# Eight buffers for gathered expert rows, with six weight-panel loads and sixteen roundings moved

## What was changed

`xg` gets eight buffers and moves from the place of `xn` into the region of `Wr` above the expert staging buffers. Panels 16 and up lie under it or behind it, so only eight raw loads (panels 0 to 15) are issued during the blocks, and fourteen instead of eight come after them. ScalarE rounds panels 8 to 15 behind the blocks, and 16 to 27 in threes behind the first four Gelus of the first hidden layer of group 0. GpSimd rounds panels 28 to 43 after issuing the gathers of group 1, and no longer before them.

```diff
-NRAW = 14
+NRAW = 8
 DVE_PAN = 8
+NXG = 8
@@
         ES = put("ES", [P, NES, EXP_COLS])
+        xg = put("xg", [P, NXG, D])
@@
-        xg = nc.alloc_sbuf_tensor_at("xg", [P, 4, D], F32, offset=xn_off)
@@
             for i in range(NBLK):
-                if i >= 4:
-                    eng.wait_ge(b_tx, i - 3)
-                eng.indirect_dma_start(out=xg[:, i % 4, :], out_offset=None, in_=xb_dram,
+                if i >= NXG:
+                    eng.wait_ge(b_tx, i - NXG + 1)
+                eng.indirect_dma_start(out=xg[:, i % NXG, :], out_offset=None, in_=xb_dram,
                                        in_offset=bass.IndirectOffsetOnAxis(ap=perm[:, i:i + 1], axis=0)
-                                       ).then_inc(dma_xg[i % 4], 16)
+                                       ).then_inc(dma_xg[i % NXG], 16)
@@
-            for w in range(NPAN - LATE, NPAN):
-                raw_there(eng, w)
-                to, raw = panel(w)
-                eng.tensor_copy(to, raw).then_inc(pool_late, 1)
+            def round_late():
+                for w in range(NPAN - LATE, NPAN):
+                    raw_there(eng, w)
+                    to, raw = panel(w)
+                    eng.tensor_copy(to, raw).then_inc(pool_late, 1)
+
             for g in range(NG - 1):
                 gather_rows(g + 1)
+                if g == 0:
+                    round_late()
@@
-            for w in range(DVE_PAN, NPAN - LATE):
-                raw_there(eng, w)
-                to, raw = panel(w)
-                eng.activation(to, raw, ACT.Copy).then_inc(act_pan, 1)
+            def round_panels(first, end):
+                for w in range(first, end):
+                    raw_there(eng, w)
+                    to, raw = panel(w)
+                    eng.activation(to, raw, ACT.Copy).then_inc(act_pan, 1)
+
+            round_panels(DVE_PAN, 2 * NRAW)
@@
                         eng.activation(sg[:, (8 * layer + m) % 3, :], bank[m % 4][:, :], ACT.Gelu,
                                        scale=colv[:, c + m:c + m + 1]).then_inc(f_act[m], 1)
+                        if g == 0 and layer == 1 and m < 4:
+                            round_panels(2 * NRAW + 3 * m, 2 * NRAW + 3 * m + 3)
```

More of the change, by code:

```diff
@@ L249, in flamingo_kernel @@
         dma_xb, dma_ys = [sem(f"dma_xb{b}") for b in range(2)], [sem(f"dma_ys{b}") for b in range(4)]
-        dma_xg = [sem(f"dma_xg{b}") for b in range(4)]
+        dma_xg = [sem(f"dma_xg{b}") for b in range(NXG)]
         dma_yg = [sem(f"dma_yg{j}") for j in range(TG)]
@@ L1338, in x_columns @@
             def x_columns(i, b):
-                eng.wait_ge(dma_xg[i % 4], 16 * (i // 4) + 16)
+                eng.wait_ge(dma_xg[i % NXG], 16 * (i // NXG) + 16)
                 if i >= 2:
@@ L1343, in x_columns @@
                 for k in range(DK):
-                    ins = eng.transpose(bank[b][:, k * P:(k + 1) * P], xg[:, i % 4, k * P:(k + 1) * P], ident[:, :])
+                    ins = eng.transpose(bank[b][:, k * P:(k + 1) * P], xg[:, i % NXG, k * P:(k + 1) * P], ident[:, :])
                 ins.then_inc(b_tx, 1)
```

## The program it belongs to

```python
# x: (2, 1024, 256); E = 16 experts, H = 128, K = 2; F = 1024
x = x + tanh(g_xattn[0]) * attention(layernorm(x), ctx)
# L0 ffn: mixture of experts on s = layernorm(x)
topk_w, topk_idx = top_k(softmax(s @ gate_w), 2); topk_w /= sum(topk_w)
h = silu(einsum('td,edh->teh', s, w1)) * einsum('td,edh->teh', s, w3)
x = x + tanh(g_ffn[0]) * (einsum('teh,ehd,te->td', h, w2, comb) + s)
x = x + tanh(g_xattn[1]) * linear_and_context_mean(layernorm(x), ctx)
# L1 ffn, on s = layernorm(x); weights ternary with one scale for each output
h = silu(s @ w1.T * w1_s) * (s @ w2.T * w2_s)
h = gelu(h @ h1.T * h1_s)
h = gelu(h @ h2.T * h2_s)
x = x + tanh(g_ffn[1]) * (h @ w3.T * w3_s)
```

## Baseline

| what | value |
|---|---|
| median of three runs | 543.27 us |
| the profiled execution, time and span | 543.67 us, 541.8 us |
| TensorE busy | 505.4 us (93%) |
| share of the gather `xg<-xb_dram,perm` in the chain that ended last | 8% |
| first and last transpose of gathered rows | 87.8 us, 162.0 us |
| Gelu of a 128x512 tile on ScalarE (L1131) | 690 ns |
| rows of group 0 gathered from `ys_dram` | issued 169.7 to 178.2 us, the last in at 181.2 us |
| first hidden layer of group 0 begins | 216 us |
| loads of panels, 512 KB each, median from issue to landing | 22, 5.6 us |

### One profiled run, no edit

How to read it: one execution, slowest core, us unless ns; L and a number is a source line. 1 busy time by engine, 2 the same in 40 slices (tenths; PEclk the granted TensorE clock), 3 DMA queues, 4 the chain that set the end, 5 groups by cost and what they waited for, 6 DMA issues and landing times.

```text
span 541.8 us, 8172 instructions
## 1 busy us (share of the span) xinstructions
PE 505.4 (93%) x2874; PEld 434.9 (80%) x2874; DVE 328.0 (61%) x886; ACT 203.6 (38%) x450; POOL 154.2 (28%) x145
## 2 busy tenths in 40 slices
PE   7879699999989689999999999999999999999994
PEld 7668578989878567888897888888888888788884
DVE  3996995787652656774736676635687534644432
ACT  3653523777768126121125322134522123621120
POOL 1773517565523485110107011106111001000000
PEclk9955889999999889999999999999999999999998
DMA  8563123899992642032004131004122001022101
GB/s 291 180 200 124 49 72 79 256 338 342 253 147 90 232 155 79 22 96 59 1 1 147 29 97 59 1 1 125 51 76 60 19 2 56 23 78 60 39 1 44
DMA packets 33921, 54.63 MB, mean 101 GB/s; under 512 B 4081, under 2 KB 17905, under 8 KB 33874
## 3 DMA queue, kind: packets, MB, share of 16 engines
q1 hardware_dynamic: 29264, 43.06, 24.8%
q0 software_dynamic: 3792, 10.36, 8.1%
q10 hardware_dynamic: 818, 0.61, 0.4%
HBM read 43.66 MB, written 10.35 MB: 100 GB/s over the span
## 4 chain that ended last, share of the span: by engine, by line
PE 75%; DVE 10%; DMA 10%; issue 2%; POOL 1%; ACT 1%; SPq 0%; POOLq 0%; DVEq 0%
PE bank L1484 21%; PE bank L1485 21%; DMA xg<-xb_dram,perm 8%; PE bank L1450 6%; PE bank L1453 6%; PE bank L1516 3%; PE bank L1515 3%; PE bank L1163 3%; PE bank L1156 2%; PE bank L1157 2%; PE bank L1158 2%; PE bank L1216 1%; PE bank L1344 1%; DMA gw<-gate 1%; DVE stats L570 1%
## 5 line engine op out<-in xcount | busy, mean ns | idle before, releaser
L1131 ACT ACTIVATE sg<-bank,colv 128x512 f32<-128x512 f32 x64 | 44.1, 690 | 188.5 <-PE bank L1485 188.5
L1484 PE MATMUL bank<-Ah,Wr 128*128 128x512 f32 x256 | 100.1, 391 | 0.0
L1484 PE MATMUL bank<-Bh,Wr 128*128 128x512 f32 x256 | 99.9, 390 | 0.0
L1485 PE MATMUL bank<-Al,Wr 128*128 128x512 f32 x256 | 99.7, 390 | 0.0
L1485 PE MATMUL bank<-Bl,Wr 128*128 128x512 f32 x256 | 99.7, 389 | 0.0
L1484 PEld LDWEIGHTS bank<-Ah,Wr 128*128 128x128 f32 x256 | 48.0, 188 | 11.0 <-DVE Al L913 0.7
L472 POOL DMA_INDIRECT xg<-xb_dram,perm x47 | 45.7, 972 | 36.3 <-PE bank L1344 27.3
L1485 PEld LDWEIGHTS bank<-Bl,Wr 128*128 128x128 f32 x256 | 48.1, 188 | 9.8
L1484 PEld LDWEIGHTS bank<-Bh,Wr 128*128 128x128 f32 x256 | 48.1, 188 | 9.8
L1485 PEld LDWEIGHTS bank<-Al,Wr 128*128 128x128 f32 x256 | 48.1, 188 | 9.7
L922 DVE CAST Ah<-sg 128x512 fp32r<-128x512 f32 x32 | 13.6, 425 | 62.9 <-ACT sg L1131 62.9
(11 more groups left out here) (215 smaller groups left out, 1048.7 us busy)
## 6 DMA issues: line engine op xcount, KB each, us to landing
Wraw<-panels SPq DMA_DIRECT2D x22, 512.0 KB, 5.6
stage<-panels SPq DMA_DIRECT2D x44, 256.0 KB, 2.6
ES<-experts SPq DMA_DIRECT2D x16, 384.0 KB, 3.6
ys_dram<-yb SPq DMA_DIRECT2D x47, 128.0 KB, 4.0
xb_dram<-xb SPq DMA_DIRECT2D x4, 512.0 KB, 3.2
X<-x SPq DMA_DIRECT2D x3, 512.0 KB, 7.3
out<-outb SPq DMA_DIRECT2D x3, 512.0 KB, 3.3
xg<-xb_dram,perm POOLq DMA_INDIRECT x47
```

The costliest lines, as they stand in the source:

```text
L1131: eng.activation(sg[:, (8 * layer + m) % 3, :], bank[m % 4][:, :], ACT.Gelu, scale=colv[:, c + m:c + m + 1]).then_inc(f_act[m], 1)
L1484: mm(bank[m % 4][:, :], Wr[:, base:base + P], h[0][:, k, :], start=k == 0, stop=False)
L1485: ins = mm(bank[m % 4][:, :], Wr[:, base:base + P], h[1][:, k, :], start=False, stop=k == FK - 1 and not general)
```

## Expected

TensorE was taken to bound the expert blocks, with waits for gathers: 69 us of blocks plus 2 to 3 to fill and drain, 72 against 78, nothing back behind them. Forecast 536.5 us, between 531.5 and 540.5.

## Timing with the edit

The kernel now needs 0.79% more time.

The changed kernel takes 548.63 us (median of 26 runs, 543.89 to 555.92), the kernel before in the same sessions 543.69 us (26 runs, 539.54 to 549.18). The ratio is 1.0079, with a 95% interval of 1.0057 to 1.0100: slower by about 0.8%, where 536.5 us had been forecast. The profiled execution took 549.62 us, with a span of 547.8 us against 541.8 us before.

A forecast was written before the change was run, and what follows sets the result against it.

The forecast's parts named there:

- Behind the blocks I expect nothing back: After the expert blocks: the moved loads, ScalarE's twelve roundings and GpSimd's sixteen late panels return none of the 6 to 7 us.
- GpSimd's sixteen late panels are wanted only by the second hidden layer: Behind the blocks: the panels GpSimd rounds late are not needed before the second hidden layer.
- The moved loads and ScalarE's twelve roundings cost nothing: Behind the blocks: fourteen loads are in before 200 us, first moved panel wanted near 235; roundings come between Gelus.
- over 6 us for a tile: First hidden layer: a tile takes TensorE over 6 us and ScalarE about 2.8 us, with the roundings between Gelus.
- The rival that was named: Hidden layer: twelve ScalarE roundings of about 0.69 us (8 us) exposed, about 550 us; slower by over 1% given 0.04.
- gathers held so that nothing is won: Expert blocks, same rival: DMA engines and not buffers hold the gathers; slower by over 1% given 0.04.
- The gain in the expert blocks, 6 to 7 us forecast: The 47 expert blocks: 72 us against 78 before, with most gather landings hidden and six fewer loads.
- 1.43 us forecast: Expert blocks: 31 of them at 1.43 us a block, the other 16, crowded by loads, at 1.55 us.

## Looking back

### Why the prediction was wrong

**The cause of the slowdown.** Sixteen roundings on GpSimd, from SBUF to SBUF and back to back for 9.45 us, were moved into the first feed-forward layer. There VectorE computes the low halves, `Al = sg - Ah`, with both operands in SBUF. One such subtraction took 8.71 us instead of 0.68 us; ScalarE's and TensorE's next tiles hung on it, TensorE was idle for 7.18 us, and its granted clock, 0.50 (1.2 GHz) from 210 to 218 us, cost about 2.8 us more. The layer took 25.5 us instead of 15.9 us. With the roundings put back before the gathers, and all else of the change kept, the kernel took 538.46 us (ratio 0.992 to the kernel before, 0.9879 to 0.9961). The kernel before with this move alone took 551.77 us (ratio 1.0209, 1.0100 to 1.0317).

The Trainium skill, in "SBUF — State Buffer", section "Who interferes with whom", says that a VectorE instruction with two SBUF inputs contends with a GpSimd instruction that reads SBUF, and that one with at most one SBUF input, outside the two-port modes, does not. The trace agrees on both: while sixteen roundings ran, the subtraction (`sg`, `Ah`, both in SBUF) was held, and in the kernel before the multiplication at 200.65 us, which reads a PSUM bank and `sg`, kept its 0.75 us beside the last of an equally unbroken run:

```profile
192.45 9.21 POOL L509 CAST Wr<-Wraw 128x512 fp32r<-128x512 f32 x16
```

```profile
192.51 2.54 DVE L885 TENSOR_SCALAR xn<-X,mv,rstd 128x256 f32<-128x256 f32 x4 [1.13 <-POOL rstd L438]
200.65 0.75 DVE L909 SCALAR_TENSOR_TENSOR sg<-bank,colv,sg 128x512 f32<-128x512 f32 x1 [3.15 <-ACT sg L1119]
```

A second VectorE instruction did pay in those rows: the normalisation of a 128x256 tile, with one large operand in SBUF, took 0.69 us instead of the 0.41 us of the changed kernel. No row shows in which mode it ran.

Of VectorE with two SBUF inputs beside such a GpSimd instruction, the Trainium skill, in "SBUF — State Buffer", section "Summary: rules for kernel authors", says that "the second one to issue **fully blocks** until the first finishes". By that I estimate a hold of one rounding at most, about 0.6 us. It was 8.71 us, so the measurement decides: the subtraction stood until the last rounding of the unbroken run, which then took 1.06 us instead of 0.61 us. Beside eight roundings the hold was 4.19 us, and it too ended beside the last of them. Why the last one gives way and none of those before it was not tested.

**"Behind the blocks I expect nothing back": this is the step that failed.** It put the cost of moving GpSimd's sixteen roundings at nothing, judged by deadlines alone. The panels were indeed in time and nobody waited for one. The sentence that GpSimd's sixteen late panels are wanted only by the second hidden layer was true, and it did not ask what else the moved instructions would stand beside. In the kernel before they ran from 192.45 to 201.66 us, and the first two-operand subtraction came at 203.15 us; the one VectorE operation that paid was the normalisation of four tiles (`xn`, in the rows above), 2.54 us there and 1.38 us after the move. So the move even gave back 1.2 us ahead of the layer, and lost 9.6 us in it.

**The moved loads and ScalarE's twelve roundings cost nothing: right.** ScalarE rounds three panels in 1.66 us behind a Gelu and is idle 1.38 us before the next one, and no engine waited for a raw panel. But the margin was less than the prediction had it, which gave TensorE over 6 us for a tile, and in both traces the Gelus of this layer follow each other at 3.63 us.

**The rival that was named, eight microseconds of exposed ScalarE roundings at about 550 us, landed near the measured time by chance.** It had the wrong engine and the wrong layer, and its other half, gathers held so that nothing is won, is not what the trace shows: the blocks did get faster.

**The gain in the expert blocks, 6 to 7 us forecast, was too large.** From the first transpose of gathered rows to the last result, the stage took 76.1 us in the changed kernel's trace and 79.0 us in that of the kernel before, 2.9 us less; four traces with the changed stage gave 75.2 to 78.3 us (the two longest with the granted clock at 0.83 and 0.84 from 150 to 160 us), two with the old one 79.0 us each. Without the harmful move the whole kernel gains 0.8%, about 4 us. The rate was right: 85 and 86 matmuls in 10 us are 1.41 and 1.40 us a block, with 1.43 us forecast. What failed is the end of the stage, 63 matmuls from 150 to 160 us. Eight gathers ahead removed the waits for gathers (12.2 us to none), and ScalarE waited 4.0 us instead for the stores of the results, which still had four buffers; TensorE's waits behind that grew from 1.3 to 3.5 us. With eight store buffers added, and the roundings before the gathers, these were 1.3 us again, the stage took 73.7 us, which is 5.3 us less than before, and the kernel 536.86 us (ratio 0.988, 0.9800 to 0.9959). With gathers four ahead and four store buffers it took 77.7 us, and the kernel 540.51 us (ratio 0.995, 0.9906 to 0.9994). So loads, gather buffers and store buffers each seem to have a part in the stage, but how the kernel's gain splits between them is open: each stage length is one trace, and the intervals of the times overlap.

### What to carry to other kernels

When work moves on an engine that seems idle, ask twice: is its result in time, and which instructions will it run beside. A run of GpSimd instructions that read SBUF, with no gap between them, held a two-operand VectorE instruction until the last of the run. A wait between them was about as good as moving them away: 539.04 and 538.46 us, against 548.63 us with the unbroken run in the layer. In a profile the sign is one instruction many times longer than its neighbours of the same shape, with another engine's unbroken run over the same stretch. And when a pipeline's input gets more buffers, look at once at its output's.

### What the runs showed of the hardware

- The hold of VectorE's 128x512 subtraction grew with the run of GpSimd roundings: 4.19 us beside eight, 8.71 and 8.63 us beside sixteen, and when each rounding waited for the one before, 0.92 us at most in the layer and 0.97 us for the first one behind it.
- The subtraction got in beside the last rounding of an unbroken run, which then took 1.06 us beside runs of sixteen and eight and 1.07 us in a run of two.
- Not every VectorE instruction is held for the run: the normalisation of a 128x256 tile, whose one large operand is in SBUF, took 0.69 us instead of 0.41 us beside an unbroken run, and four of them went through in its first 2.6 us.
- With gaps GpSimd pays instead: its median rounding took 819 ns against 607 ns back to back, and the sixteen took 14.00 us instead of 9.45 us.
- TensorE's granted clock was 0.50 (1.2 GHz) when it came out of a stall of 7.18 us, and 1.00 again from 218 us, after fourteen matmuls 0.43 us apart. After a stall of 2.67 us, beside eight roundings, it was 0.96 from 213 to 215 us and 0.50 from 215 to 217 us.
- In the last blocks' stretch the DMA engines were busy at 1.03 of their time while moving 135 GB/s, against 344 GB/s at 1.02 while panels were loaded. Why was not tried.
